# Two small reads on ScalarE's DMA queue ahead of the first weight block, and 24 stand-in matmuls for 30

### What does this kernel compute?

```python
x = x + _L0_xattn_ref(_layernorm(x), ctx_4096, ...)     # fake_quant(x) @ fake_quant(ctx)
x = x + _L0_ffn_ref(_layernorm(x), ...)                 # base + routed LoRA
x = x + _L1_xattn_ref(_layernorm(x), ctx_4096, ...)     # q, k, v, softmax, o
x = x + _L1_ffn_ref(_layernorm(x), ...)                 # gated low-rank product
...
v = (cross_attention_states @ v_proj_w.T).reshape(B, KV, NUM_KV_HEADS, HEAD_DIM).transpose(0, 2, 1, 3)
```

### What does the change do?

ScalarE's queue issues two reads before its first wait. Each takes 64 bytes of each of the 128 rows of the first weight block, one at the row's start and one 8 KB on, into a small tile that nothing reads. SyncE waits for both before it sends the output. The stand-ins ahead of the first real matmul are 24 and not 30. `ITEMS[0][1]` is the number of the first weight block, and `BLK` is 4096 numbers, a whole row.

```diff
-WARM_UP, FILL = 30, 3
+WARM_UP, FILL = 24, 3
+TOUCH = 16
...
+        touched = sb("touched", [P, 2, TOUCH], F32)
...
+        touch_in = sem("touch_in")
...
+                sp.wait_ge(touch_in, 32)
                 for i, (n, cols) in enumerate(LAST_PIECES):
                     sp.wait_ge(y_added, i + 1)
...
+
+                for n in range(2):
+                    act.dma_start(touched[:, n, :], wblk[ITEMS[0][1], :, n * BLK // 2:n * BLK // 2 + TOUCH]).then_inc(touch_in, 16)
 
                 for kind, n, half in FIRST_HALVES:
                     cols = start_columns(half)
```

### What does the profiler show before the change?

The page is one execution under the profiler, slowest core; times in us unless marked ns, Lnnn a source line. Parts: engine busy times, 40 slices in busy tenths (PEclk is TensorE's granted clock), DMA queues, the critical chain, the costliest instruction groups (busy, mean ns, idle before and its releaser), DMA issues.

```text
span 423.9 us, 6169 instructions; the slowest of 8 cores (422.2 to 423.9 us)
## 1 busy us (share of the span) xinstructions
PE 416.7 (98%) x2203; PEld 218.1 (51%) x2203; DVE 354.2 (84%) x782; ACT 272.1 (64%) x541; POOL 1.3 (0%) x10
## 2 busy tenths in 40 slices
PE   8999999999999999999999999999999999999996
PEld 3444444454455544555545555555555555556664
DVE  1679986982589998799995988989989898989983
ACT  2649664233256654666636868889989898899530
POOL 1000000000000000000000000000000000000000
DMA  7899997371826658478771340454545564546401
GB/s 114 280 277 298 278 271 197 81 196 49 188 69 189 193 147 208 109 158 201 179 160 48 99 101 12 138 121 103 165 112 152 119 170 106 153 112 180 106 0 49
DMA packets 18782, 62.36 MB, mean 147 GB/s; under 512 B 2368, under 2 KB 2752, under 8 KB 18752
## 3 DMA queue, kind: packets, MB, share of 16 engines
q1 hardware_dynamic: 18752, 61.98, 57.3%
HBM read 61.45 MB, written 0.52 MB: 146 GB/s over the span
## 4 chain that ended last, share of the span: by engine, by line
PE 90%; DVE 5%; DMA 2%; issue 1%; ACT 0%; SPq 0%; DVEq 0%
PE psum L1090 48%; PE psum L1045 14%; PE psum L1167 9%; PE psum L1196 8%; PE psum L1182 6%; PE psum L1101 2%; DMA v_mem<-in_ctx_t 2%; PE psum L1209 1%; DVE w_mem L655 1%; DVE c_mem L924 1%; DVE w_mem L861 1%; PE psum L1121 1%; PE psum L1059 1%; PE psum L1290 0%; PE psum L1283 0%
## 5 line engine op out<-in xcount | busy, mean ns | idle before, releaser
L1090 PE MATMUL psum<-w_mem,c_mem 128*128 128x512 f16 x768 | 169.7, 379 | 0.5 <-DVE c_mem L836 0.3
L1090 PEld LDWEIGHTS psum<-w_mem,c_mem 128*128 128x128 f16 x768 | 75.0, 98 | 88.2 <-DVE c_mem L836 0.8
L655 DVE SCALAR_TENSOR_TENSOR w_mem<-stage,w_mem 128x1024 f16<-128x1024 f32 x84 | 100.1, 1219 | 0.7 <-ACT w_mem L477 0.2
L480 ACT ACTIVATE w_mem<-stage 128x1024 f16<-128x1024 f32 x80 | 82.2, 1068 | 0.7 <-DMA stage<-in_wblk 0.7
L527 ACT ACTIVATE junk<-psum 128x128 bf16<-128x128 f32 x96 | 25.2, 280 | 51.5 <-PE psum L1090 51.5
L1167 PE MATMUL psum<-k_mem,q_mem 128*128 128x512 f16 x192 | 46.7, 379 | 0.4 <-DVE stat L861 0.3
L861 DVE CUSTOM_DVE_ANT_0 w_mem<-psum,maskt 128x1024 f32<-128x1024 f32 x32 | 39.0, 1220 | 8.6 <-issue 8.3
L616 ACT ACTIVATE c_mem<-psum 128x512 f16<-128x512 f32 x64 | 34.7, 597 | 17.8 <-PE psum L1182 17.8
L1045 PE MATMUL psum<-w_mem,h_mem 128*128 128x512 f16 x192 | 44.0, 379 | 0.7 <-DVE h_mem L879 0.7
L1090 PE MATMUL psum<-w_mem,ht 128*128 128x512 f16 x192 | 42.9, 379 | 0.0
L924 DVE TENSOR_TENSOR c_mem<-psum,c_mem 128x512 f16<-128x512 f32 x64 | 41.1, 684 | 0.6 <-ACT c_mem L616 0.6
(11 more groups left out here) (165 smaller groups left out, 397.0 us busy)
## 6 DMA issues: line engine op xcount, KB each, us to landing
stage<-in_wblk SPq DMA_DIRECT2D x92, 512.0 KB, 5.5
k_mem<-in_ctx_kn SPq DMA_DIRECT2D x8, 512.0 KB, 6.0
v_mem<-in_ctx_t SPq DMA_DIRECT2D x5, 512.0 KB, 7.2
stage<-in_wblk SPq DMA_DIRECT2D x8, 256.0 KB, 9.3
v_mem<-in_ctx_t SPq DMA_DIRECT2D x6, 256.0 KB, 9.2
stage<-in_wra SPq DMA_DIRECT2D x1, 544.0 KB, 7.6
xa<-in_x SPq DMA_DIRECT2D x1, 512.0 KB, 5.8
stage<-in_lora_b SPq DMA_DIRECT2D x1, 512.0 KB, 6.8
```

The lines of the kernel that those rows point to most:

```text
L480: nc.scalar.activation(parts(q, 0), staged(q), ACT.Copy, scale=WSC).then_inc(w_hi, 1)
L655: nc.vector.scalar_tensor_tensor(parts(q, 1), staged(q), WSC, parts(q, 0), ALU.mult, ALU.subtract)\
L1090: ins = nc.tensor.matmul(bank[u % UNIT_BANKS], left, w[r][:, k, :], start=(k == 0 and (l, r) == PASSES[0]), stop=(k == KC - 1 and (l, r) = ...
```

### How long did it take before?

| what | value |
|---|---|
| time, median of 3 runs (lowest to highest) | 425.88 us (425.74 to 425.88) |
| the profiled execution's own time | 425.63 us |
| its span on the slowest core (all cores) | 423.9 us (422.2 to 423.9) |
| TensorE matmul busy | 416.7 us, 98% of the span, 2203 matmuls |
| VectorE busy | 354.2 us, 84% |
| ScalarE busy | 272.1 us, 64% |
| DMA | 62.36 MB, mean 147 GB/s |
| mean granted TensorE clock, lowest and highest core | 0.999 and 1.000 |

### Faster or slower?

Slower: a run takes 0.87% more time than it did.

The changed kernel took 429.50 us (median of 6 runs, 428.46 to 430.71) against 425.81 us of the kernel before, run beside it: a ratio of 1.0087, 95% interval 1.0077 to 1.0098, so it is slower by 3.7 us. The forecast was 424.7 us.

A forecast was written before the change was run, and what follows sets the result against it. The prediction took TensorE, busy 98% of the span, to bound the kernel. An earlier start of its real work gave 425.88 - 1.2 = 424.7 us, range 423.7 to 426.3 us.

The forecast's parts named there:

- What bounds the kernel: Whole span: TensorE bounds it, busy 98%; nearly all of its gain at the start should reach the end.
- The small reads pay the slow accesses sooner: Kernel start: reads on another queue pay slow first row accesses about 1.5 us sooner, of ScalarE's 3.48 us idle.
- the third piece: Weight piece holding the row's middle, touched by the second read; TensorE would need its low part about a microsecond sooner.
- The low part: Low part of the third piece, started at 18.76 us; TensorE would need it about a microsecond sooner.
- strongest rival: Kernel start: 256 small reads compete with the first pieces, delaying them about 1.5 us: 427.4 us; slower given chance 0.14.
- Six fewer stand-ins free 1.29 us: Before the first real group: six stand-ins at 0.216 us removed, real work from about 9.0 us if data comes early.
- If the reads only move nothing, TensorE idles 1.3 us longer and the time stays at 425.9 us.: Before the first real group: idle replaces stand-ins, time stays 425.9 us; within 0.2% given chance 0.29.
- The sum: Whole kernel: 425.88 - 1.2 = 424.7 us; faster by over 0.2% given chance 0.57.

### Why was the prediction wrong?

The change cost 3.7 us for two reasons that meet in one place: the small reads made the first weight piece land later, and with fewer stand-ins ahead of it TensorE then idled so long (4.44 us on the slowest core) that its clock fell to half.

**What bounds the kernel.** The step was that TensorE sets the time and that a shift of its dense work reaches the end. This held, and turned against the forecast: on the slowest core 2.8 us of later start and 3.0 us of work lost to the lower clock gave a span 5.7 us longer.

**The small reads pay the slow accesses sooner.** This is the step that failed. The prediction read the DMA engines that were 89% busy at 69 GB/s as the cost of the first access to each row of the weight block, and held that 64-byte reads on another queue would pay it early, so that the first weight piece would come about 1.5 us sooner. It came later, at 10.39 us on average over the cores against 8.72 us. The two 8 KB reads took 5.3 and 10.6 us on the slowest core, and the piece landed 5.6 us after the first of them. With two such reads and 30 stand-ins the kernel took 426.73 us, and with the reads pointed at context rows that the first transfer reads anyway 426.97 us, both against 425.4 us; with one row instead of 128 in each read, it was at 425.81 us against 425.7 us, as before the change. So what delays the needed transfers is a second stream of reads of 64 bytes over all 128 rows beside them, whichever of the two blocks it reads. The issuing itself fitted into ScalarE's idle start, as the prediction said. The Trainium skill says in DMA: Bandwidth & Descriptors, section Issuing engines are not separate DMA queues, that transfers started by different engines run on the same 16 DMA engines and interleave. The runs fit that: reads that ScalarE started moved a piece that SyncE had started from 8.72 to 10.39 us.

The read in the middle of the rows did not help either. It touches what the prediction calls the third piece, the fifth of the eight transfers of 256 KB; ScalarE began on that at 16.77 us on average, against 15.36 us before. (The low part started at 18.76 us that the prediction names is the sixth transfer's.)

The prediction had most of this as its strongest rival: small reads that compete with the first pieces and delay them by about 1.5 us. The delay measured was 1.7 us on average in the changed kernel and 1.0 us with the same reads and 30 stand-ins, and it needs no slow first accesses to the weight block, as the reads of context rows show. How the reads delay the pieces was not found. They do not fill the DMA engines: from 4 to 8 us these were 73% busy on average over the cores at 87 GB/s, against 90% at 84 GB/s before. What makes the rate so low there in either kernel was not found either; it may still be a cost of first accesses, but reads of 64 bytes don't take it away.

**Six fewer stand-ins free 1.29 us.** The size was right (the stand-ins end 1.1 to 1.3 us earlier on average) and worth nothing, because the stand-ins were not what the real work waited for. In the kernel before, four cores idled 0.2 to 1.2 us after the stand-ins, and on the other four the data had been ready for 0.4 us at most. With 24 stand-ins alone the weight piece came at 8.84 us on average and the first group still started at 9.69 to 11.43 us, against 9.49 to 10.74 us before.

**"If the reads only move nothing, TensorE idles 1.3 us longer and the time stays at 425.9 us."** This failed too, and the lower clock that it leaves out is the larger part of the outcome. The prediction put the longer idle at nothing. With 24 stand-ins and no small reads the kernel took 426.80 us (ratio 1.0027), because on some cores the clock fell to half right after the longer idle; on one that idled 2.24 us this cost 1.7 us. The stand-ins held the clock; they did not just fill time. The Trainium skill, TensorE: Matmul & The Clock Gate, section What's actually happening, puts it so that the throttled state is the default and activity releases it; the trace agrees, with a clock of 1.00 before the idle of 4.44 us and 0.50 after it.

**The sum.** The late data alone, with the small reads and 30 stand-ins, is 1.3 to 1.5 us; the missing stand-ins alone are 1.2 to 1.4 us, by all signs the clock, since the one run of ten without a fall took 425.20 us. Both together cost 3.7 us and not 2.7 us: the two lengthen the same idle, to 4.44 us on the slowest core, and then the low clock costs more (3.0 us of work there, against 1.7 us) and falls on more core executions (31 of 48, against 1 of 64 with the reads alone and 14 of 80 with 24 stand-ins alone). When 38 stand-ins bridge the idle, the clock falls nowhere and 427.3 us remain, so about 2 us of the 3.7 us come from the clock. The prediction's rival of 427.4 us had the late data and left out those 2 us.

### What carries over to other kernels?

A small read put in front of a large one is not free because it is small or on another engine's queue: one or two reads of 128 rows of 64 bytes on a second queue made the first 256 KB piece of weights come 0.7 to 1.7 us later on average, so look at the time to landing of both before counting on a prefetch. Stand-in matmuls ahead of the first real work are cut only once the data is shown to be there: price the idle that is left, and ask on the slowest of all cores whether the clock survives it. Two small delays into the same idle stretch can cost more together than the sum of each: here 3.7 us against 2.5 to 2.9 us.

### What did the runs show of the hardware?

A read of 8 KB as 128 rows of 64 bytes, beside transfers of 256 KB, took 5.3 and 10.6 us to landing on the slowest core of the changed kernel; pointed at rows that another queue was reading, 5.1 and 10.1 us on the slowest core.

From 4 to 8 us the 16 DMA engines moved 84 GB/s at a busy share of 0.90 in the kernel before, and 87 GB/s at 0.73 with the small reads beside. So the busy share alone does not say how much they move.

Ahead of the first real group the idle of each core and what the granted clock did next, from the profiled runs. It stayed full after 1.74 and 2.10 us (changed kernel), 2.03 us (24 stand-ins alone), 2.13 us (one small read, 30 stand-ins) and 2.26 us (reads on context rows, 30 stand-ins). It fell to half after 2.24 and 2.27 us (24 stand-ins alone), and after 2.68, 2.93, 2.95, 3.76, 4.44 and 4.64 us (changed kernel). So idles of 2.24 and 2.26 us ended differently. The fall takes 1.7 us from full speed (mean clock of the core 0.995 or 0.996) or twice that (0.992), and what of it lies in the idle costs nothing.
